# Weaving the first projections and the first local softmax into the chunk-attention tile loop of an eight-core transformer block

### What is the reference?

```python
def chunk_attn(x, Wq, bq, Wk, bk, Wv, bv, Wo, bo):      # x: 4 x 4096 x 1024, 16 heads of 64
    summary = ...                                       # mean of each chunk of 64 tokens: 64 rows
    q = x @ Wq + bq; k = summary @ Wk + bk; v = summary @ Wv + bv
    scores = where(chunk_end <= position, q @ k.T / 8, -inf)
    return softmax(scores) @ v @ Wo + bo

def layer(x, wqkv, qs, ksc, wo, lg, lb, w1, b1, w2, b2):     # 8 heads of 64, twice
    q, k, v = split(shift_token(x) @ wqkv, 3)
    q, k = rotary(l2norm(q) * qs, l2norm(k) * ksc)
    x = x + local_attention(q, k, v) @ wo               # window 512, this block and the one before
    h = layernorm(shift_token(x)) * lg + lb
    a, g = split(h @ w1 + b1, 2)                        # 2 x 2730 columns
    return x + (a * gelu(g)) @ w2 + b2

x = x + chunk_attn(layernorm(x), ...)
x = x + layer(layer(layernorm(x), ...), ...)
```

### What was edited?

The projections of the first three key groups and the first softmax stretch are cut into pieces and put into the first attention's tile loop: from step 10 two pieces behind each of a step's three parts, from step 19 one piece. The step `ph` is gone; buffers are placed at hand-chosen offsets, and single waits guard those that share memory. The query weight `wqT` is loaded ahead of `wv`, and `f_v` and `f_b` move into the loop's steps 0 to 2. The loop keeps 7 instead of 11 input tiles, one `se` instead of two and two `arow` instead of five. Its transposes use halves of the PSUM tile `pg`, which `ox2` uses too, and leave `pt` and `pv` to the woven pieces. In `on` the multiplication by the reciprocal moves from VectorE to GpSimd. Evictions of `f_k` and `f_v` become two wide instructions each, and `f_v`'s moves from ScalarE to VectorE. All eight casts of the first layer's `w1` are issued in the loop.

```diff
...
-NXR = 11
+NXR = 7
...
+KV_STEP, SM_STEP = 10, 19
...
-                 "f_v": ("a",), "f_r": ("a",), "f_a": ("a",), "f_b": ("a",), "os": ("a",), "ot": ("t",),
-                 "ox2": ("b0", "b1"), "oy": ("v",), "kq": ("a",), "kn": ("v",) if s.n % 2 == 0 else ("t",),
+                 "f_v": ("a",), "f_r": ("a",), "f_a": ("a",), "f_b": ("a",), "os": ("a",), "ot": ("b0",),
+                 "ox2": ("b0", "b1"), "oy": ("b1",), "kq": ("a",), "kn": ("v",) if s.n % 2 == 0 else ("t",),
                  "kr": ("t", "v") if s.n == QK0[s.g] else ("v",), "vp": ("a",), "S": ("a",),
...
-    for i in range(4):
+    for i in range(2):
         o.put("oml", i=i)
-    for k in ("f_sum", "f_tr", "f_k", "f_v", "f_r"):
+    for k in ("f_sum", "f_tr", "f_k", "f_r"):
         o.put(k)
-    for i in range(4):
+    for i in range(3):
         o.put("oxl", i=i)
     for i in range(8):
         o.put("f_a", i=i)
-    for i in range(8):
-        o.put("f_b", i=i)
-    o.put("ora", i=0)
+    pieces = early_groups()
     for i in range(NWT + 7):
-        if i + 4 < NWT:
-            o.put("oxl", i=i + 4)
-            o.put("oml", i=i + 4)
-        if i + 1 < NWT:
-            o.put("ora", i=i + 1)
-        if 0 <= i - 4 < NWT:
-            o.put("or", i=i - 4)
-        if 0 <= i - 1 < NWT:
-            o.put("on", i=i - 1)
-        if 0 <= i - 4 < NWT:
-            o.put("oa", i=i - 4)
-        if 0 <= i - 2 < NWT:
-            o.put("ot", i=i - 2)
-        if 0 <= i - 5 < NWT:
-            o.put("oc", i=i - 5)
-        if 0 <= i - 6 < NWT:
-            o.put("oy", i=i - 6)
-        if i < NWT:
-            o.put("os", i=i)
-            o.put("oe", i=i)
-        if 0 <= i - 3 < NWT:
-            o.put("ox2", i=i - 3)
-        if i in (4, 9, 14, 19):
-            o.put("w1c", l=0, i=i // 5)
-        if i == 2:
-            o.put("wqld", l=0)
-        for kind, at in first_kv(i):
-            o.put(kind, **at)
-
-
...
+        for part, steps in enumerate(outer_step(i)):
+            for kind, at in steps:
+                o.put(kind, **at)
+            if i >= KV_STEP:
+                n = 1 if i >= SM_STEP else 2
+                for kind, at in sum(pieces[:n], []):
+                    o.put(kind, **at)
+                pieces = pieces[n:]
+    for kind, at in sum(pieces, []):
+        o.put(kind, **at)
+
+
+def outer_step(i):
+
+    here = lambda kind, back: [(kind, dict(i=i - back))] if 0 <= i - back < NWT else []
+    lead = [("oxl", dict(i=j)) for j in (range(3, NXR) if i == 3 else [i] if NXR <= i < NWT else [])]
+    if 1 <= i and i + 1 < NWT:
+        lead.append(("oml", dict(i=i + 1)))
+    lead += here("or", 4) + here("on", 1) + here("ora", 2) + here("oa", 4) + here("ot", 2) + here("oc", 5) + here("oy", 6)
+    mid = here("os", 0) + here("oe", 0)
+    if i == 0:
+        mid.append(("f_v", {}))
+    if i in (1, 2):
+        mid += [("f_b", dict(i=4 * i - 4 + j)) for j in range(4)]
+    last = here("ox2", 3)
+    if i % 3 == 0 and 3 <= i <= 24:
+        last.append(("w1c", dict(l=0, i=i // 3 - 1)))
+    if i == 2:
+        last.append(("wqld", dict(l=0)))
+    if i in (24, 26):
+        last.append(("w2ld", dict(l=0, i=i // 2 - 12)))
+    return lead, mid, last
+
+
+def early_groups():
+
+    out = [[("kvl", dict(g=0, i=j)) for j in range(3)]]
+    for g in range(3):
+        beats = kv_beats_of(g)
+        for beat in beats:
+            out.append(beat)
+            if g < 2 and beat[-1][0] == "kx" and beat[-1][1]["i"] == 0:
+                out[-1] = beat + [("kvl", dict(g=g + 1, i=j)) for j in range(3)]
+    slots = [[]]
+    for kind, at in b_part(-1)[0]:
+        if kind == "slot":
+            slots.append([])
+        else:
+            slots[-1].append((kind, at))
+    return out + slots
 
 
 def kv_beats(f):
 
+    return kv_beats_of(f + 2)
+
+
+def kv_beats_of(g):
...
-    o.put("ph", i=0)
     o.put("b2ld", l=0)
-    part, left = b_part(-1)
-    for kind, at in part:
-        o.put(kind, **at)
-        if kind == "wm" and at["i"] == 0:
-            o.put("w2ld", l=0)
+    for i in range(RW1):
+        o.put("w1l", l=0, i=i)
+    left = []
     for f in range(2 * NG):
         for kind, at in a_part(f, left):
             o.put(kind, **at)
...
+        xnT = [at(homes[i], f"xnT{i}", [128, DIM], BF16) for i in range(NWT)]
+        Aw = at(F0, "Aw", [128, 8 * DIM], BF16)
+        se = at(F0 + 16384, "se", [128, DIM], F32)
+        arow = [at(off, f"arow{i}", [4, DIM], BF16) for i, off in enumerate((F0 + 20480, 15360))]
+        Bw = at(F0 + 22528, "Bw", [128, 8 * DIM], BF16)
+        po = [at(F0 + 38912 + 2048 * i, f"po{i}", [128, DIM], BF16) for i in range(3)]
+        pto = [at(F0 + 45056 + 2048 * i, f"pto{i}", [128, DIM], BF16) for i in range(2)]
+        xfb = [at(F0 + 49152 + 2048 * i, f"xfb{i}", [128, DIM], BF16) for i in range(2)]
+        xfT = [at(F0 + 53248 + 4096 * i, f"xfT{i}", [128, 2 * DIM], BF16) for i in range(2)]
+        nmo = at(F0 + 61440, "nmo", [128, 128], F32)
+        x2r = [at(F1 + 4096 * i, f"x2r{i}", [128, DIM], F32) for i in range(NXR)]
+        bob = at(F1 + 28672, "bob", [128, DIM], F32)
...
+        wkb, wqTb, wvb, woutb = (at(off, nm, [128, 8 * DIM], BF16) for off, nm in (
+            (17408, "wkb"), (F0 + 38912, "wqTb"), (F0 + 22528, "wvb"), (F1 + 12288, "woutb")))
+        fw = [wkb, wvb, wqTb, woutb]
...
-                    sy.wait_ge(s_ph, i + 1)
                 elif k == "oxl":
-                    if i == 0:
-                        for old in (BY["f_k", 0].a, BY["f_v", 0].a):
-                            sy.wait_ge(full_a[old % 2], old // 2 + 1)
+                    if i == 3:
+                        old = BY["f_b", 7].a
+                        sy.wait_ge(full_a[old % 2], old // 2 + 1)
                     if i >= NXR:
                         sy.wait_ge(s_oc, i - NXR + 1)
                         if i - NXR >= 3:
                             sy.wait_ge(s_xfs[i % NXR], xf_no(i - NXR))
                     sy.dma_start(out=x2r[i % NXR], in_=xs_d[i]).then_inc(s_xo[i % NXR], 16)
...
                 elif k == "w1l":
+                    if i == 0:
+                        for q in range(NWT - NXR, NWT):
+                            sy.wait_ge(s_xfs[q % NXR], xf_no(q))
+                        sy.wait_ge(s_oc, NWT)
...
+                    if i == 0 and s.g > 0:
+                        old = BY["vp", V0[s.g] - 1].a
+                        sy.wait_ge(s_kd, QK0[s.g])
                         sy.wait_ge(free_a[old % 2], old // 2 + 1)
+                    if i == 0 and l == 0:
+                        p = (G.u0 + G.wd - 1) // 256
+                        for pair in range(max(p - 1, 0), p + 1):
+                            sy.wait_ge(s_xts[pair % 2], 16 * (pair // 2 + 1))
                     if l == 1 and i == 0:
                         for q in range(2):
                             last = [m for m in range(2 * NT0) if m % 2 == q
                     if X.l == 1:
...
-                    if i in (2, 12, 29, 31):
-                        w = (2, 12, 29, 31).index(i)
+                    if i in (2, 12, 30, 31):
+                        w = {2: 0, 12: 2, 30: 1, 31: 3}[i]
...
-                elif k == "ph":
-                    for q in range(NWT - NXR, NWT):
-                        gp.wait_ge(s_xfs[q % NXR], xf_no(q))
-                    for q in range(2):
-                        gp.wait_ge(s_xts[q], 16 * (6 - q))
-                    gp.memset(phc, 0.0).then_inc(s_ph, 1)
...
+                elif k == "on":
+                    rz = nmo[:, 64 * (i % 2) + 32:64 * (i % 2) + 48]
+                    p = po[i % 3].rearrange("p (h c) -> p h c", c=64)
+                    gp.wait_ge(s_oz, i + 1)
+                    gp.tensor_tensor(out=p, in0=p, in1=rz.unsqueeze(2).broadcast_to([128, 16, 64]),
+                                     op=OP.mult).then_inc(s_on, 1)
...
                 elif k == "ot":
                     t.wait_ge(s_on, i + 1)
-                    t.wait_ge(free_t, s.t)
+                    if s.b0 > 0:
+                        t.wait_ge(free_b[0], s.b0)
                     for c in range(8):
-                        mm = t.transpose(ptb[:, 128 * c:128 * c + 128], po[i % 3][:, 128 * c:128 * c + 128], ident)
-                    mm.then_inc(full_t, 1)
+                        mm = t.transpose(pgb[:, 128 * c:128 * c + 128], po[i % 3][:, 128 * c:128 * c + 128], ident)
+                    mm.then_inc(full_b[0], 1)
                 elif k == "ox2":
-                    t.wait_ge(free_t, BY["ot", i].t + 1)
+                    t.wait_ge(free_b[0], BY["ot", i].b0 + 1)
+                    if i == 0:
+                        for q in (6, 7):
+                            old = BY["f_b", q].a
+                            t.wait_ge(free_a[old % 2], old // 2 + 1)
                     for hf in range(2):
                         turn = s.b1 if hf else s.b0
                         if turn > 0:
...
                 elif k == "oy":
                     t.wait_ge(s_oc, i + 1)
```

(101 more changed lines are left out.)

121 lines of the change are left out of this document (39 added, 82 removed).

### Where does the old version spend its time?

How to read it: one execution, slowest core, us unless ns; L and a number is a source line. 1 busy time by engine, 2 the same in 40 slices (tenths; PEclk the granted TensorE clock), 3 DMA queues, 4 the chain that set the end, 5 groups by cost and what they waited for, 6 DMA issues and landing times.

```text
span 2227.7 us, 41813 instructions; the slowest of 8 cores (2202.0 to 2227.7 us)
## 1 busy us (share of the span) xinstructions
PE 1957.5 (88%) x13112; PEld 1054.3 (47%) x13112; DVE 1266.9 (57%) x2294; ACT 855.8 (38%) x1791; POOL 373.7 (17%) x433
## 2 busy tenths in 40 slices
PE   3469996678999979999999998898998999999897
PEld 2234443244554545555555554454554545545453
DVE  6659995765464545465655652555546565555621
ACT  3234453253253343452543533424334243342420
POOL 0032430000030110110201201113022130221303
PEclk8589997789999989999999999999999999999989
DMA  9894987484685784866737858869386693866852
GB/s 238 216 192 115 174 144 139 109 145 129 189 155 126 199 145 131 182 132 187 161 112 202 153 156 183 238 209 192 116 210 149 201 212 120 226 138 208 174 171 95
DMA packets 206498, 371.55 MB, mean 167 GB/s; under 512 B 103929, under 2 KB 124025, under 8 KB 204176
## 3 DMA queue, kind: packets, MB, share of 16 engines
q1 hardware_dynamic: 184592, 259.76, 44.3%
q0 software_dynamic: 21696, 109.13, 25.8%
HBM read 341.50 MB, written 86.57 MB: 192 GB/s over the span
## 4 chain that ended last, share of the span: by engine, by line
PE 62%; DMA 14%; DVE 8%; issue 5%; DVEq 4%; SPq 4%; ACT 3%; ACTq 0%; POOL 0%; POOLq 0%
PE pg L1332 31%; PE pg L1345 7%; PE pa L1206 5%; DMA pr<-pr 5%; DMA xin<-xf_sp 3%; PE pa L1241 3%; PE pa L1300 2%; SPq L870 2%; DMA wqkvb<-xs 2%; PE pa L1252 2%; PE pa L1168 2%; DVEq L1532 1%; PE pg L1185 1%; DMA x_sp<-rs 1%; DVE small L1696 1%
## 5 line engine op out<-in xcount | busy, mean ns | idle before, releaser
L1332 PE MATMUL pg<-hT,w1r 128*128 128x384 bf16 (+1 forms) x4224 | 706.8, 326 | 1.1 <-DMA w1r<-w1b_sp 0.9
L1332 PEld LDWEIGHTS pg<-hT,w1r 128*128 128x128 bf16 x4224 | 408.4, 98 | 282.9 <-issue 20.1
L1345 PE MATMUL pg<-w2s,ms 128*128 128x512 bf16 (+1 forms) x1628 | 439.5, 382 | 8.8 <-DVE ms L1785 8.8
L1785 DVE SCALAR_TENSOR_TENSOR ms<-pg,small,gl 128x384 bf16<-128x384 f32 (+1 forms) x264 | 163.2, 618 | 361.3 <-PE pg L1332 361.3
L1465 ACT ACTIVATE pr<-pa,small 128x640 bf16<-128x640 f32 (+5 forms) x296 | 223.3, 754 | 332.7 <-DVE small L1696 274.6
L1495 ACT ACTIVATE gl<-pg,small 128x384 bf16<-128x384 f32 (+1 forms) x264 | 153.5, 582 | 489.7 <-PE pg L1332 489.5
L1696 DVE TENSOR_REDUCE small<-pa 128x1 f32<-128x640 f32 (+5 forms) x296 | 227.5, 769 | 150.8 <-PE pa L1255 149.4
L1060 POOL TENSOR_TENSOR rs<-rs,b2b 128x512 f32<-128x512 f32 (+1 forms) x74 | 93.9, 1270 | 566.5 <-DMA rs<-mid_sp 555.9
L1345 PEld LDWEIGHTS pg<-w2s,ms 128*128 128x128 bf16 (+1 forms) x1628 | 130.1, 98 | 82.9 <-issue 14.4
L1206 PE MATMUL pa<-xTb,wqkvb 128*128 128x384 bf16 (+1 forms) x800 | 144.8, 326 | 4.5 <-ACT x1t L1512 3.5
L1252 PE MATMUL pa<-kring,qz 128*128 128x128 bf16 (+4 forms) x640 | 126.6, 287 | 12.9 <-ACT pr L1465 10.2
(11 more groups left out here) (170 smaller groups left out, 2419.9 us busy)
## 6 DMA issues: line engine op xcount, KB each, us to landing
w1r<-w1b_sp SPq DMA_DIRECT2D x264, 512.0 KB, 4.3
w1b_sp<-w POOLq DMA_DIRECT2D x14, 1536.0 KB, 17.4
mid_sp<-xin POOLq DMA_DIRECT2D x72, 256.0 KB, 4.7
rs<-mid_sp SPq DMA_DIRECT2D x72, 256.0 KB, 5.4
wqkvb<-xs SPq DMA_DIRECT2D x32, 512.0 KB, 8.8
x2r<-xs SPq DMA_DIRECT2D x22, 512.0 KB, 13.0
xf_sp<-x2r POOLq DMA_DIRECT2D x18, 512.0 KB, 14.0
xTb<-xT_sp SPq DMA_DIRECT2D x24, 384.0 KB, 6.6
```

Of the source, the lines that this page charges most:

```text
L1332: mm = t.matmul(pg[:, 512 * q:512 * q + w], w1r[n % RW1][:, 1024 * q + 128 * c:1024 * q + 128 * c + 128], hT[:, 388 * c + c0:388 * c + c0 ...
L1345: mm = t.matmul(pg[0:X.m, 512 * hf:512 * hf + 512], ms[:, 388 * j + q0:388 * j + q0 + X.m], w2s[:, DIM * j + 512 * hf:DIM * j + 512 * hf + ...
L1785: v.scalar_tensor_tensor(out=ms[:, c0:c0 + w], in0=pg[:, 512:512 + w], scalar=b1[l][:, NJ + i:NJ + i + 1], in1=gl[n % 2][:, 0:w], op0=OP.a ...
```

### How fast was the old version?

| what | value |
|---|---|
| time, median of 3 runs | 2234.71 us (2224.64 to 2425.27) |
| the profiled execution | 2229.26 us; span of its slowest core 2227.7 us, the cores 2202.0 to 2227.7 us |
| TensorE (PE) busy | 1957.5 us, 88% of the span |
| VectorE (DVE) busy | 1266.9 us, 57% |
| ScalarE (ACT) busy | 855.8 us, 38% |
| GpSimd (POOL) busy | 373.7 us, 17% |
| mean granted TensorE clock | 0.948 to 0.956 of full, by core |
| DMA | 371.55 MB, mean 167 GB/s |

### What was predicted before the run?

TensorE's work, about 280 us, was taken as the bound from tile loop to first feed-forward matmul: about 95 us plus 222 us, 317 instead of 377, saving 60 us. Forecast 2172 us, range 2142 to 2216.

### Did it help?

New time over old: 1.0352, so slower.

The changed kernel took 2309.6 us (median of 4 runs, 2308.99 to 2313.69). Its ratio to the kernel before is 1.0352, with a 95% interval of 1.0322 to 1.0383: it is slower by 3.5%, where 2172 us had been forecast. In some executions of a kernel the cores of a die run at a lower granted clock and take some per cent longer; the times and ratios here leave these out. The profiled execution spans 2308.1 us on its slowest core, core 7; the cores lie between 2285.4 and 2308.1 us, and their granted clock between 0.933 and 0.939.

The account below looks back on a forecast made before the run.

Parts of the forecast that it names:

- a gain of 60 us: Tile loop to first feed-forward matmul: interleaving its two stretches takes 317 us instead of 377; faster by over 2% given 0.66.
- an engine with time to spare: GpSimd, taking over the multiplication: gains at most 22 times 2.36 us, 52 us beside 67, and stays far from full.
- The step that failed: After the first ten tile steps: the remaining 200 us of TensorE's work, at nine tenths busy, take about 222 us.
- its first ten steps: Start of the first attention's tile loop: these get no filler and cost as now or a little more, about 95 us.
- the idle time that the weaving was to fill: Projections and softmax behind the loop, 345 to 565 us: TensorE busy 161.77 of 220 us; the loop's matmuls can fill the rest.
- The named rival: Tile loop: shared PSUM banks make tiles wait, 22 times 2.4 us; with seven buffers about 2225 us; no chance of its own.
- The other half of that rival: Tile loop: seven input buffers at a fuller DMA help eat nearly all the gain; no separate size or chance given.
- Loading the query fold's weight earlier: Load of the query fold's weight, moved earlier by the change: may save a few us.

### Why was the prediction wrong?

The change made the kernel slower by 3.5% (2309.6 us; ratio 1.0352, 1.0322 to 1.0383), where a gain of 60 us was forecast. Two things make up the loss, and all of it lies ahead of the first feed-forward matmul, which comes 84.4 us later in the mean of the cores.

**The first half is the order of loads on GpSimd; this is shown.** The prediction looked at GpSimd only as an engine with time to spare, 52 us of new multiplications beside the 67 us that it was already busy. But GpSimd also issues the loads of the next weights, in program order. In the changed kernel its multiplications wait for VectorE ahead of those loads, so the loads of wo and wqkv, 4 MB together, were issued at 160 us instead of 138 us, while the DMA was 14% busy from 130 to 160 us. Then they, four input tiles and a cast of w1 filled the DMA to 95%, a 6 KB mask row landed 38.19 us after its issue, and TensorE waited 30.0 us for it. With only these two loads moved ahead of the loop, issued at 111 us, that wait was gone and the kernel took 2275.49 us, ratio 1.0183 (1.0119 to 1.0247) instead of 1.0352: about half of the loss, with the first feed-forward matmul 30.7 us earlier. Issuing them later instead, at tile step 5, with the casts later too and the mask row ahead of the tiles, did not help: the wait moved to the first projection, 40.5 us, and the kernel took 2319.92 us. The prediction put this cost at nothing, as no step of it asked what stands behind the multiplications in GpSimd's order.

**The second half is the woven stretch; where the time goes is shown, why only in part.** The step that failed was to count TensorE alone: 200 us of its work from the tenth tile on, nine tenths busy, would take 222 us. From the tenth tile to the first feed-forward matmul the changed kernel took 368 us in the mean of the cores, where the kernel before took 317 us. Both numbers in that step were off. TensorE's work was larger: the same matmuls kept it busy for 262 us, and for 248 us already in the kernel before. (The prediction let the loop start at 155 us and its first ten steps end at 250 us, but in the kernel before the first tile's scores start at 143.5 us and the tenth's at 216 us on its slowest core; and it reckoned the projections at full clock, while the granted clock in the woven tiles was 0.81 on the slowest core.) And it was busy 71% of the time, not 90%. What was lost is overlap. From the traces of all eight cores, the time in which TensorE and VectorE are busy, both at once, or neither (us, from tile 9 to the first feed-forward matmul):

```
            length   TensorE   VectorE   both    neither
before       316.7     248.3     229.1   180.7      20.1
changed      368.4     262.3     230.4   140.7      16.3
```

The stretch is 52 us longer, of which 40 us are lost overlap and 14 us more busy time of TensorE. In the twelve tiles from 9 to 21 alone both engines were busy together for 99.3 of 107.7 us before and for 94.4 of 255.9 us after: for 151 of these 255.9 us just one of the two was at work. What was woven in runs in turns rather than side by side. And the idle time that the weaving was to fill was mostly not free. Behind those tiles TensorE stood idle for 67 of 209 us in the kernel before, but for 47 of these VectorE was at work; both were idle for only 20 us. What the runs add on the reason:

- No single chain explains it. With the inverse-root pieces spread to one per part, TensorE's wait for them fell from 31.5 to 12.7 us, and the time stayed: 2306.45 us, ratio 1.0335 (1.0287 to 1.0382).
- VectorE's time lies on the path. With the roots' Newton steps left out, which took 11.0 us of work off VectorE, the stretch became 11.0 us shorter. This is one trace against one.
- VectorE's operations get longer by being woven. With the loads early, the same 391 instructions of VectorE between tile 9 and the first feed-forward matmul take 243 us in sum when woven and 220 us with all pieces behind the loop; the reductions and what reads PSUM stay the same, and what grows are operations on SBUF (the last section shows two beside GpSimd's). How much of the 52 us this makes was not tried by itself.
- The weaving is not the whole of this loss. With the loads early and all pieces behind the loop the kernel took 2332.02 us, worse than woven: ratio 1.0401 (1.0311 to 1.0491). Its loop took 153 us for those twelve tiles without any piece in it, against 108 us before, with TensorE waiting 46.3 us for mask rows; these are queued behind reloads of input tiles, which wait for the tiles' stores. There are now 7 tiles and 2 rows instead of 11 and 5, and a row is issued one step ahead instead of four. The casts of w1, now all eight in the loop, share the DMA; how much is due to which was not tried.
- Most of what weaving gains, it gains where the loop runs out. With most of the projections' pieces woven only into the last steps the first feed-forward matmul stood at 600.0 us, with all pieces behind at 629.4 us, with the weaving from step 10 at 589.5 us. The kernel before already filled those last steps, so the weaving into full steps added little that was new. The first two of these numbers hold the 45 us that the twelve tiles lose to late mask rows. Without that loss they would be about 556 and 584 us (an estimate from these traces, by subtraction), so the weaving into full steps may itself be a loss; a run with the rows on time was not made.

Why the two engines overlap so little in the woven tiles, and how the remaining 1.8% divides between the fewer buffers, the pieces' order and the weaving into full steps, stays open. The removal of the barrier was not tried by itself either: in the kernel before, the load of the first attention input behind it stood 36.83 us in the chain of waits, but any gain there is part of the stretch that ended up longer.

**The named rival was the wrong one.** The prediction's strongest way to a longer time was the shared PSUM banks, 2.4 us a tile. Between tiles 4 and 9, where nothing is woven in yet and the banks are already shared, a tile took 9.3 us against 9.0 before: under 0.3 us, about a tenth of that. The other half of that rival, the seven input buffers, showed only in the runs without weaving into the full steps; in the woven kernel TensorE waited for no mask row over tiles 9 to 21.

**Two smaller steps.** Loading the query fold's weight earlier was to save a few us. No saving is seen: the first tile starts 14.2 us earlier, as the output fold moved out from ahead of it into the loop, where it costs the same 14.2 us, and tile 3 starts at 165.8 us in both kernels. In the kernel before TensorE had waited for no weight there. The multiplication on GpSimd is a gain when the loads come early: with it on VectorE, and loads issued at 112 us too, the kernel took 2291.69 us (1.0295, 1.0260 to 1.0331), against 2275.49 us with it on GpSimd. Of the 12.5 us by which the first feed-forward matmul comes later then, 8.6 lie in tiles 9 to 21 and 6 ahead of the first tile.

### What carries over to other kernels?

Before moving arithmetic to an engine that also issues transfers, read what stands behind it in that engine's order: here two loads slipped by 22 us against before, and issuing them early took the loss from 3.5 to 1.8%, though the engine was idle most of the time. Before weaving two stages, count the time in which neither of the two busiest engines works, 20 us here, and not the idle time of one, 67 us. Here a loop in which two engines were both above 90% busy lost most of their overlap to work that hops between them. And price an interleaving by what the same pieces take in the place where they already run, not by one engine's sum of busy time.

### What did the runs show of the hardware that was not expected?

Some of VectorE's operations on SBUF stand still while GpSimd computes. Timelines of the changed kernel, VectorE and then GpSimd (start, us, what): the same two operations take 2.25 and 2.54 us beside GpSimd's two, and 0.55 us each right after them.

```profile
365.50 2.25 DVE L1656 SCALAR_TENSOR_TENSOR pr<-pr 48x384 f32<-48x384 f32 x1
367.83 2.54 DVE L1658 TENSOR_TENSOR pr<-pr 48x384 f32<-48x384 f32 x1
...
371.10 0.55 DVE L1656 SCALAR_TENSOR_TENSOR pr<-pr 48x384 f32<-48x384 f32 x1
371.72 0.55 DVE L1658 TENSOR_TENSOR pr<-pr 48x384 f32<-48x384 f32 x1
```

```profile
365.08 2.27 POOL L1027 TENSOR_TENSOR po<-po,nmo 128x1024 bf16<-128x1024 bf16 x1 [20.24 <-DVE nmo L1595]
367.31 2.64 POOL L1022 TENSOR_TENSOR x2r<-x2r,bob 128x1024 f32<-128x1024 f32 x1
```

Each VectorE operation ends about 0.4 us after the GpSimd operation beside it. The profile counts the waiting as busy time of VectorE, so its busy share overstates its work. The operation's own size does not set how long it is held up: where the Newton steps were left out, nine operations on a single column took between 126 and 2200 ns (min, median and max below), the long ones beside GpSimd's.

```profile
L1663 DVE SCALAR_TENSOR_TENSOR pr<-pr x9: 126/151/2200, 263.8 to 412.1; 48x1 f32<-48x1 f32 x9
```

The Trainium skill, page "SBUF — State Buffer", section "Who interferes with whom", says that a VectorE instruction with two SBUF inputs contends with a GpSimd instruction that reads SBUF, that the lock on their shared ports is exclusive, and that the order of issue decides which of the two is held up; this trace agrees, 2.25 us beside 0.55 us. Moving the multiplication back to VectorE did not pay all the same: with the loads early in both, the kernel took 2291.69 us that way and 2275.49 us with it on GpSimd.
